# Image statistics and a centring moved between two engines in a convolution kernel

**Profiler page.** One profiled execution on the slowest core, in us unless ns is written; L12 is line 12 of the kernel. 1 busy time (PEld: TensorE's weight loads), 2 busy tenths in 40 slices (PEclk: granted clock), 3 DMA queues, 4 the chain that ended last, 5 costly groups with the idle time before them and its releaser, 6 DMA issues.

```text
span 192.5 us, 2339 instructions; the slowest of 8 cores (191.1 to 192.5 us)
## 1 busy us (share of the span) xinstructions
PE 170.6 (89%) x934; PEld 96.3 (50%) x934; DVE 166.2 (86%) x199; ACT 82.7 (43%) x90; POOL 3.0 (2%) x38
## 2 busy tenths in 40 slices
PE   6795906899999999999999999999799999999940
PEld 4332303355455555555555555555455555555630
DVE  0053899899999999999999999999789984999993
ACT  3545995888778654634393080000961011000000
POOL 4000000000000000000000000000000000000000
PEclk9755555599999999999999999999999999999995
DMA  2999999000000000000000000000000000029947
GB/s 49 222 272 328 321 338 332 23 3 0 2 0 0 3 0 0 0 3 0 0 0 3 0 0 2 0 3 0 0 0 0 3 0 0 0 89 410 356 188 323
DMA packets 2938, 15.76 MB, mean 82 GB/s; under 512 B 344, under 2 KB 352, under 8 KB 2528
## 3 DMA queue, kind: packets, MB, share of 16 engines
q1 hardware_dynamic: 2928, 15.62, 24.1%
HBM read 9.07 MB, written 6.55 MB: 81 GB/s over the span
## 4 chain that ended last, share of the span: by engine, by line
PE 46%; DVE 36%; DMA 6%; issue 5%; ACT 4%; SPq 1%; DVEq 0%; POOL 0%; POOLq 0%
PE ps L897 45%; DVE xs L845 6%; DMA w_full<-w0t_dram 6%; DVE xs L748 6%; DVE stats L565 4%; DVE common L682 3%; DVE xs L853 2%; DVE prod L737 2%; DVE prod L733 2%; DVE xs L760 2%; DVE u L718 1%; DVE t_rows L698 1%; DVE w_full L536 1%; PE ps L878 1%; ACT w_lo L396 1%
## 5 line engine op out<-in xcount | busy, mean ns | idle before, releaser
L897 PE MATMUL ps<-u,w_hi 128*128 128x395 f16 (+3 forms) x588 | 104.5, 333 | 3.4 <-ACT u L442 2.2
L897 PEld LDWEIGHTS ps<-u,w_hi 128*128 128x128 f16 x588 | 57.4, 99 | 46.3 <-issue 4.1
L897 PE MATMUL ps<-u,w_lo 128*128 128x395 f16 (+3 forms) x294 | 53.7, 330 | 0.0
L897 PEld LDWEIGHTS ps<-u,w_lo 128*128 128x128 f16 x294 | 28.6, 98 | 20.2
L454 ACT ACTIVATE prod<-ps,bias,evac_scale 128x800 f32<-128x800 f32 x16 | 15.4, 1012 | 31.0 <-DVE xs L748 20.2
L718 DVE SCALAR_TENSOR_TENSOR u<-t_rows,row_scale,u 128x1600 f16<-128x1600 f32 (+1 forms) x14 | 22.7, 1643 | 3.0 <-ACT u L432 2.2
L432 ACT ACTIVATE u<-t_rows,row_scale 128x1600 f16<-128x1600 f32 (+1 forms) x12 | 18.1, 1517 | 12.0 <-DVE t_rows L708 8.5
L682 DVE SCALAR_TENSOR_TENSOR common<-xs 128x1600 f32<-128x1600 f32 (+2 forms) x16 | 22.4, 1403 | 0.0
L536 DVE SCALAR_TENSOR_TENSOR w_full<-ps,w_full 128x512 f32<-128x512 f32 (+1 forms) x10 | 6.0, 632 | 13.1 <-ACT w_lo L396 12.1
L748 DVE SCALAR_TENSOR_TENSOR xs<-prod,xs 128x800 f32<-128x800 f32 x18 | 16.7, 986 | 0.0
L878 PE MATMUL ps<-common 16*128 16x512 f32 (+1 forms) x20 | 14.9, 924 | 1.7 <-DMA common<-lora_dram 1.7
(11 more groups left out here) (75 smaller groups left out, 93.8 us busy)
## 6 DMA issues: line engine op xcount, KB each, us to landing
xs<-x_dram SPq DMA_DIRECT2D x6, 800.0 KB, 17.5
out_dram<-xs SPq DMA_DIRECT2D x3, 1600.0 KB, 6.1
xs<-x_dram SPq DMA_DIRECT2D x4, 400.0 KB, 19.8
w_full<-w0t_dram SPq DMA_DIRECT2D x2, 768.0 KB, 8.9
out_dram<-xs SPq DMA_DIRECT2D x1, 800.0 KB, 3.7
w_full<-w0t_dram SPq DMA_DIRECT2D x2, 384.0 KB, 9.4
out_dram<-xs SPq DMA_DIRECT2D x1, 480.0 KB, 3.1
out_dram<-xs SPq DMA_DIRECT2D x1, 320.0 KB, 2.7
```

The costliest lines, as they stand in the source:

```text
L897: return nc.tensor.matmul(plane(ps[:, bank_of(k, co) + bank, 0:(t1 - t0) * W])[:, :, o0:o1], w[:, ci, UNITS[s][1][k], kw, co * P:(co + 1) ...
```

**Starting point.**

- Time, median of 3 runs (lowest, highest): 216.96 us (194.19, 217.23)
- The profiled execution's own time: 194.28 us
- Its span, slowest core (core 1): 192.5 us
- Busy: PE, DVE, ACT: 170.6, 166.2, 82.7 us
- First product of group 0, of group 1: 34.59, 49.00 us
- PE idle just ahead of them: 1.82, 0.42 us
- Granted TensorE clock 28 to 34, 34 to 39, 39 to 49 us: 0.50, 0.61, 1.00

**Reference program.**

```python
def _gn(v, G=32, eps=1e-5):
    B_, C_, H_, W_ = v.shape
    g = v.reshape(B_, G, C_ // G, H_, W_)
    m = jnp.mean(g, axis=(2, 3, 4), keepdims=True)
    s = jnp.var(g, axis=(2, 3, 4), keepdims=True)
    return ((g - m) / jnp.sqrt(s + eps)).reshape(v.shape)

# x: (8, 256, 80, 80) f32, W0: (256, 256, 3, 3), lora_A: (8, 2304), lora_B: (256, 8)
def _L0_conv_ref(x, W0, lora_A, lora_B):        # SCALING = 2
    base_out = _conv(x, W0)                     # 3x3, stride 1, padding 1
    low = _conv(x, lora_A.reshape(8, 256, 3, 3))
    delta = jnp.einsum('or,brhw->bohw', lora_B, low)
    return base_out + SCALING * delta

out = x + _L0_conv_ref(_gn(x), W0, lora_A, lora_B)
```

**Patch.** The diff without its lines of declarations for the constants' count:

```diff
@@ constants
-ACT_QUARTERS = (0, 2)
-ACT_COLS = ((QUARTER, QUARTER), (QUARTER, QUARTER))
+ACT_PARTS = (((0, 0, 2), (1, 0, 2), (2, 0, 4)), ((0, 0, 4), (2, 0, 4)))
 DVE_PIECES = [[(q, piece) for q in range(QUARTERS) for piece in range(PIECES)
-               if q not in ACT_QUARTERS or piece * PIECE >= ACT_COLS[c][ACT_QUARTERS.index(q)]] for c in range(NC)]
+               if not any(q == part[0] and part[1] <= piece < part[2] for part in ACT_PARTS[c])] for c in range(NC)]
@@ ScalarE, take_stats
-                q, cols, record = ACT_QUARTERS[n], ACT_COLS[c][n], stats[:, c, n, :]
-                at = len(ACT_QUARTERS) * c + n
+                (q, p0, p1), record = ACT_PARTS[c][n], stats[:, c, n, :]
+                cols, at = (p1 - p0) * PIECE, len(ACT_PARTS[0]) * c + n
+                junk, j0 = ((0, 0), (0, cols), (1, 0), (2, 0), (3, 0))[at]
                 act.wait_ge(x_loaded[c][q], 16)
-                rows = quarter(c, q)[:, 0:cols]
+                rows = quarter(c, q)[:, p0 * PIECE:p1 * PIECE]
@@ ScalarE
+            take_stats(0, 0)
+
             act.wait_ge(w_scale_ready, 1)
             for n in range(2):
                 round_w(n)
-            take_stats(0, 0)
             take_stats(0, 1)
+            take_stats(0, 2)
             round_w(2)
-            take_stats(1, 0, lambda: take_root(0))
-
-            act.wait_ge(scale_ready, 1)
-            round_first_hi(0)
+            centre(0, 0, 0)
+            take_root(0)
+
+            def first_hi():
+                act.wait_ge(scale_ready, 1)
+                round_first_hi(0)
+
+            take_stats(1, 0, first_hi)
             centre(0, 0, 1)
             take_stats(1, 1, lambda: round_hi(0, 0, 1))
             round_w(3)
@@ VectorE, start_transform
                 if s == 0 and g == 0:
-                    dve.wait_ge(dve_centred, c + 1)
+                    dve.wait_ge(act_centred, (1, 4)[c])
                     if c == 1:
-                        dve.wait_ge(act_centred, 3)
+                        dve.wait_ge(dve_centred, 1)
                 elif s == 0:
-                    dve.wait_ge(act_centred, (1, 4)[c])
+                    dve.wait_ge(act_centred, (2, 5)[c])
                 elif half == 1:
-                    dve.wait_ge(act_centred, (5, 7)[c])
+                    dve.wait_ge(act_centred, (6, 8)[c])
@@ VectorE
             take_w_scale()
+            take_pieces(0, range(2))
             merge(6)
+            take_pieces(0, range(2, 4))
+            merge(7)
             lo_w(0)
-            merge(7)
-            take_pieces(0, range(2))
             merge(8)
-            take_pieces(0, range(2, PIECES))
+            take_pieces(0, range(4, 6))
             merge(9)
-            lo_w(1)
-            take_pieces(0, range(PIECES, len(DVE_PIECES[0])))
+            take_pieces(0, range(6, len(DVE_PIECES[0])))
             take_moments(0)
-            take_scale(0, lambda: centre(0, 0, 0), lambda: start_transform(0, 0, 0, 0),
+            take_scale(0, lambda: None, lambda: start_transform(0, 0, 0, 0),
                        lambda: end_transform(0, 0, 0, 0))
             start_transform(0, 0, 0, 1)
             end_transform(0, 0, 0, 1)
+            take_pieces(1, range(1))
             round_lo(0, 0, 0)
-            take_pieces(1, range(2))
+            take_pieces(1, range(1, 2))
             start_transform(0, 0, 1)
             end_transform(0, 0, 1)
+            lo_w(1)
             take_pieces(1, range(2, len(DVE_PIECES[1])))
             round_lo(0, 0, 1)
             take_moments(1)
```

More of the change, by code:

```diff
@@ L84 @@
 PIECES = QUARTER // PIECE
-ACT_QUARTERS = (0, 2)
-ACT_COLS = ((QUARTER, QUARTER), (QUARTER, QUARTER))
+ACT_PARTS = (((0, 0, 2), (1, 0, 2), (2, 0, 4)), ((0, 0, 4), (2, 0, 4)))
 DVE_PIECES = [[(q, piece) for q in range(QUARTERS) for piece in range(PIECES)
-               if q not in ACT_QUARTERS or piece * PIECE >= ACT_COLS[c][ACT_QUARTERS.index(q)]] for c in range(NC)]
-CONSTS = 5 + NC * len(ACT_QUARTERS)
-RECORDS = [len(ACT_QUARTERS) + 2 * len(DVE_PIECES[c]) for c in range(NC)]
+               if not any(q == part[0] and part[1] <= piece < part[2] for part in ACT_PARTS[c])] for c in range(NC)]
+CONSTS = 5 + sum(len(parts) for parts in ACT_PARTS)
+RECORDS = [len(ACT_PARTS[c]) + 2 * len(DVE_PIECES[c]) for c in range(NC)]
 CENTRE_PARTS = ((0, 21), (21, 41), (0, 11), (11, 21))
@@ L343, in _ @@
             for c in range(NC):
-                for n, cols in enumerate(ACT_COLS[c]):
+                for n, cols in enumerate((p1 - p0) * PIECE for _, p0, p1 in ACT_PARTS[c]):
                     nc.gpsimd.memset(stats[:, c, n, 0:1], float(cols)).then_inc(consts_ready, 1)
@@ L373, in take_stats @@
             def take_stats(c, n, between=lambda: None):
-                q, cols, record = ACT_QUARTERS[n], ACT_COLS[c][n], stats[:, c, n, :]
-                at = len(ACT_QUARTERS) * c + n
+                (q, p0, p1), record = ACT_PARTS[c][n], stats[:, c, n, :]
+                cols, at = (p1 - p0) * PIECE, len(ACT_PARTS[0]) * c + n
+                junk, j0 = ((0, 0), (0, cols), (1, 0), (2, 0), (3, 0))[at]
                 act.wait_ge(x_loaded[c][q], 16)
-                rows = quarter(c, q)[:, 0:cols]
-                nc.scalar.activation(x_junk[2 * at][:, 0:cols], rows, ACT.Identity, scale=1.0 / cols,
+                rows = quarter(c, q)[:, p0 * PIECE:p1 * PIECE]
+                nc.scalar.activation(x_junk[2 * junk][:, j0:j0 + cols], rows, ACT.Identity, scale=1.0 / cols,
                                      accum_out=record[:, 1:2]).then_inc(rec_mean, 1)
@@ L383, in take_stats @@
                 act.wait_ge(rec_mean, at + 1)
-                nc.scalar.activation(x_junk[2 * at + 1][:, 0:cols], rows, ACT.Square, scale=-1.0,
+                nc.scalar.activation(x_junk[2 * junk + 1][:, j0:j0 + cols], rows, ACT.Square, scale=-1.0,
                                      bias=record[:, 1:2], accum_out=record[:, 2:3]).then_inc(rec_ready, 1)
@@ L561, in take_pieces @@
                     q, piece = DVE_PIECES[c][n]
-                    at = len(ACT_QUARTERS) + 2 * n
+                    at = len(ACT_PARTS[c]) + 2 * n
                     dve.wait_ge(x_loaded[c][q + (q == QUARTERS - 1 and piece >= PIECES // 2)], 16)
@@ L582, in take_moments @@
             def take_moments(c):
-                dve.wait_ge(rec_ready, len(ACT_QUARTERS) * (c + 1))
+                dve.wait_ge(rec_ready, sum(len(parts) for parts in ACT_PARTS[:c + 1]))
                 dve.wait_ge(pieces_ready, sum(len(pieces) for pieces in DVE_PIECES[:c + 1]))
```

**Estimate beforehand.** The prediction took the end to move with group 1's first product, which follows VectorE's moments of group 1. With those 0.4 us later, 194.3 + 0.4 = 194.7 us, 8 times in 10 between 193.2 and 196.3 us.

**Effect.** New time over old: 1.0031, so close to no change.

| | before | after |
|---|---|---|
| Median of 21 runs each | 194.54 us | 195.11 us |
| Ratio after to before | | 1.0031, 95% interval 1.0021 to 1.0041 |
| The profiled execution's own time | 194.28 us | 195.00 us |
| Its span, slowest core (core 1 in both) | 192.5 us | 193.2 us |

The change made the kernel slower by 0.6 us (0.0031 x 194.5), a small amount but clear of noise. The 216.96 us that stands ahead of the prediction is a median in which two of three runs were disturbed ones; the comparison leaves such runs out.

What follows compares the result with a forecast made beforehand.

Steps and rivals of the forecast that it cites:

- group 1's moments: VectorE's moments of channel group 1: forecast to start at 43.55 us, 0.4 us later than 43.12.
- What bounds the kernel: From group 1's first product, about 49 us, TensorE runs 59 us without a gap; the end moves with that product.
- The second centring: ScalarE's second centring: forecast to end at 36.8 us, about 10.1 us after the moments' start (before: 36.95), VectorE waiting.
- the gain ahead of group 0's moments: VectorE loses a low part (1.01 us) and a 0.8 us wait; moments start at about 26.7 instead of 27.96 us.
- The sum: Whole kernel: 194.3 + 0.4 = 194.7 us, with nothing later removed.
- clock drop: Way to a slower end: TensorE's clock drops from 2.4 to 1.2 GHz in the new gap; about 198.2 us.
- late quarter: Way to a slower end: first image quarter lands late, everything behind it slides by a microsecond; about 198.2 us.
- TensorE's idle time: TensorE starts group 0 earlier, then idles about 2 us more ahead of group 1.

**Why the prediction was right in direction and wrong in the size.**

**The main cause.** The kernel got 0.6 us slower (ratio 1.0031, interval 1.0021 to 1.0041) because VectorE now needs 16.60 us instead of 15.14 from its moments of group 0 to those of group 1, more than it gains by starting 0.9 us earlier. The main cause is that ScalarE took over the first centring of group 0. Moved alone in the kernel before, this gave a ratio of 1.0032, 0.62 us, the whole of the loss. The rest of the change cancels: with the statistics' new order added, the ratio was 1.0006, 0.50 us less, and the low part's move behind the second transform of group 0, which completes the change, cost 0.48 us again. With the centring alone taken back from the changed kernel the ratio was 0.9983, that is 0.9 us less. (Each of these differences is uncertain by 0.2 to 0.3 us.)

VectorE sheds 1.08 us of work by the centring's move. But ScalarE needs 1.70 us for the same rows, and a Square pass of 1.61 us that ran in a wait before stands now behind the first high roundings. So its second centring ends 9.8 us after the start of group 0's moments instead of 9.0 us, and VectorE stands idle 1.66 us for it. The centring and the Square pass moved together in every run, so their shares are not told apart. The low part left the way to group 0's moments, where half of its time went in waits anyway, and now stands ahead of group 1's moments, where each of its 0.9 us counts.

**What bounds the kernel.** It was forecast that the end moves with group 1's first product, and that this follows the moments of group 1. This held in the kernel before, the changed one and four variants of it: the product comes 5.86 to 5.95 us after those moments in every core, from 2.3 us after its start TensorE's next unbroken piece lasts 59.15 or 59.16 us, and the first product came 0.65 us later for a time that is 0.6 us longer.

**The second centring.** Forecast for 36.8 us, 10.1 us after the moments' start, with VectorE waiting for it. Measured at 36.64 us, 9.8 us after, and the wait is 1.66 us. The wait was forecast rightly, the way to it 0.3 us too long. The Trainium skill, in "ScalarE: Activation LUTs", section "What ACT_TABLE_LOAD costs", gives such a pass with a bias by pointer (N+335)/1.2 ns; that would be an estimate of 1.68 us for 1,680 columns, and the trace agrees with 1.70. The Trainium skill also says, in "VectorE: DVE Perf Modes", section "The perf-mode tier table (the rule you actually need)", that an fp32 `tensor_scalar` from SBUF goes at twice the rate of a `tensor_tensor`. The trace agrees: 1.08 us for the centring of 1,680 columns, against 1.82 us for a TENSOR_TENSOR of 1,600 columns later in the same kernel. So the centring was moved away from the engine on which it is cheap.

**The step that failed: the gain ahead of group 0's moments.** They were forecast to start at about 26.7 instead of 27.96 us, 1.26 us earlier, since ScalarE's records would be there at 26.6. The mean gain over the cores was 0.88 us. On core 1 it was 1.13 us, but 0.36 us of that is the filter's scale, which happened to come earlier in that execution; counted from the scale the gain was 0.77 us. ScalarE's records were there at 26.36 us on that core, in time. What the step left out is that VectorE now reaches the pieces of the last quarter before the transfer has landed, and waited 1.02 us for it there, so that a part of what the low part's removal freed was spent on waiting (and in four of the eight cores ScalarE's record came last all the same, by 0.26 to 0.51 us): with the low part put back ahead of group 0's last pieces the time fell by 0.5 us, although there it costs 1.01 us of VectorE's time, and placed in that wait it cost nothing that can be seen (ratio to before 0.9978). A smaller error went the other way: the distance from one moments' start to the next was forecast 1.7 us longer (43.55 - 26.7 - 15.16) and got 1.46 us longer, which is the 0.3 us of the second centring. So group 1's moments, forecast 0.43 us later and measured 0.31 us later on core 1, look like a hit; as a mean over the cores they came 0.58 us later. The closeness on core 1 is luck: two errors and an earlier load cancel.

**The sum.** The rise was put at 0.4 us and measured as 0.6 us (0.4 to 0.8 by the interval): the direction was right, the size a third too small, by the step above. (The sum's own terms, 43.12 - 0.5 + 0.95, make 43.57 and not 43.55 us.) Its base failed as well: 194.3 us is the one profiled execution of the kernel before, whose median is 194.54 us. Held against that median, the 194.7 us forecast is hardly a rise at all, 0.2 us, where 195.11 us was measured. Nor does the forecast say from which terms it has the 198.2 us of a clock drop or a late quarter; no run here shows that price.

**TensorE's idle time.** Forecast at about 2 us more, without a price of its own in the likeliest case. Measured 2.0 us on core 1 (0.30 + 0.60 + 1.56 - 0.42), though only 1.1 us of it directly ahead of group 1, and it has no price: in the kernel before, the idle time there was from nothing to 1.49 us depending on the core, and group 1's first product came 5.86 to 5.88 us after the moments all the same; and with the low part in VectorE's wait the slowest core kept 1.55 us of it and the kernel was 1.0 us faster than the changed one. The way to a slower end by a clock falling in that gap didn't happen: the granted clock was 1.00 in all eight cores from 49.7 to 53 us, and group 1's first 24 products took 4.52 us, as before.

**What to carry to other kernels.**

Work that is taken off the busiest engine pays only if the engine that takes it isn't the next one that the busy engine waits for: look up what the receiver had still to deliver, and count how much later that comes, with the time that the work takes on the receiver. A piece of work that is free to move belongs in a wait, and not merely further back: moved from ahead of the second moments into the wait for the last transfer, the same 1.01 us made the kernel 1.0 us faster. And where loads arrive at varying times, measure the distance between two events of the program's own order over all cores: it was the same within 0.06 us in every core before and after the change, while the starts varied by 1.6 us.

**What the runs showed of the hardware.**

The granted clock in group 0's first products differs between cores of one execution, and the end doesn't show it. After the change, core 1 needs 5.77 us for the first 24 products, and its clock stands at 0.50 (1.2 GHz) at first. Core 3 runs at 1.00 (2.4 GHz) and needs 4.23 us for the same ones. Busy time by stretch of core 1 and of core 3 (columns: PE, PEld, DVE, ACT, POOL, granted clock, DMA share, GB/s), and TensorE's timeline of core 1 and of core 3:

```profile
32.70:34.70 2.00, 2.00 (x7) 0.91 (x8) 1.79 (x4) 1.82 (x2) 0.46 (x2) 0.50 0.25 102
```

```profile
32.70:34.70 2.00, 2.00 (x13) 1.09 (x12) 1.79 (x3) 1.98 (x2) 0.45 (x2) 1.00 0.38 155
```

```profile
32.66 5.77 PE L906 MATMUL ps<-u,w_hi 128*128 128x400 f16 x24 [1.01 <-ACT u L443]
```

```profile
32.50 4.23 PE L906 MATMUL ps<-u,w_hi 128*128 128x400 f16 x24 [1.01 <-ACT u L443]
36.56 1.18 PE L906 MATMUL ps<-u,w_lo 128*128 128x400 f16 x6
39.58 1.19 PE L906 MATMUL ps<-u,w_lo 128*128 128x400 f16 x6 [1.84 <-DVE w_lo L661]
...
49.20 1.02 PE L906 MATMUL ps<-u,w_hi 128*128 128x400 f16 x5 [1.56 <-ACT u L443]
```

Both had 14 warm-up products (matmuls whose results are not used) before and the same idle time of 1.01 us. Core 3 then waits 1.84 us for the second filter tile's low part where core 1 waits 0.30, and both start group 1 at the same distance from VectorE's moments of that group: 49.20 - 43.27 = 5.93 us and 49.37 - 43.43 = 5.94 us. What makes one core's clock rise earlier than another's is not shown. TensorE being fast here buys only waiting.
